# Ranking edges two tiles per pass, offsets by products with diagonals, and attention's second pass moved beside the degree count

### Which function is being tuned?

```python
deg = segment_sum(ones, row, n); dinv = rsqrt(deg); norm = dinv[row] * dinv[col]
def _gcn_conv(x, W, b): 
    h = x @ W
    return segment_sum(h[col] * norm[:, None], row) + b
# GNN: three relu(_gcn_conv) of widths 512, then @ Wfc + bfc
# mix: q, k, v = x @ W_qkv (4 heads of 32); k = softmax over the nodes
#      context = k^T v per head;  out = (q @ context) @ W_out + b_out
xn = layernorm(x)
x = x + gnn(xn, edge_index) + mix(xn)
x = x + ffn(layernorm(x))          # 8 experts, top 2
```

### What does the change do?

- A pass of the ranking takes two tiles: the mask of a pair holds 1 for the edges of its first tile and 1024 for those of its second, so that one scan (in f32) counts both. There are 25 passes, and no count ahead: the scan's last column is the count of both tiles, read per pass.
- The starts of tiles are worked out per group of five pairs, split into two limbs, and spread onto the edges by TensorE: eight products per pair, of the pair's mask (ten buffers, fp16) with diagonals that GpSimd makes from the limbs, summed in four banks over all pairs. VectorE then unpacks the two counts and adds the sums.
- The transposes of `x` and the keys' projections are interleaved with the passes. The keys' projections use one bank.
- Attention's second pass moves into the block `place`, two tiles ahead of each round of degree products. The mixing products that need its result follow the degrees.
- The tables of the slots (`even`, `table`) are computed at the end of the ranking.

```diff
@@ -357,16 +350,12 @@
                        ).then_inc(self.s_negated, 1)
 
     def project(self, pe, t):
-        if t == 0:
-            pe.wait_ge(self.s_negated, 1)
-            pe.wait_ge(self.s_preset, 5)
-            pe.wait_ge(self.s_kept, TILES)
         if t >= 2:
             pe.wait_ge(self.s_split, 2 * (t - 1))
         for c in range(KD):
-            pe.matmul(self.k.bank[4 + t % 2][:, 0:D].rearrange("p (a n) -> p a n", a=2), self.xT(t, c),
+            pe.matmul(self.k.bank[t % 2][:, 0:D].rearrange("p (a n) -> p a n", a=2), self.xT(t, c),
                       self.k.Wqkv[:, c, 1:3, :], start=c == 0, stop=False)
-        pe.matmul(self.k.bank[4 + t % 2][:, 0:P], self.ones, self.negmax, start=False, stop=True
+        pe.matmul(self.k.bank[t % 2][:, 0:P], self.ones, self.negmax, start=False, stop=True
...
@@ -406,6 +391,11 @@
         @block.scalar
         def _(act):
             act.activation(placing.numbers, k.iota[:, :], ACT.Copy).then_inc(placing.s_deg, 1)
+            for i in range(PAIRS):
+                for t in k.context.pair(i):
+                    k.context.split(act, t)
+                placing.loops_by_scalar(act, i)
+            placing.root(act)
             act.wait_ge(s_norm, 1)
             for h in range(HID // DH):
...
-            for i in range(PAIRS):
-                placing.loops_by_scalar(act, i)
-            placing.root(act)
             placing.high(act)
 
         @block.tensor
         def _(pe):
+            k.context.project(pe, 0)
+            for i in range(PAIRS):
+                for t in k.context.pair(i):
+                    if t < TILES - 1:
+                        k.context.project(pe, t + 1)
+                    k.context.sum(pe, t)
+                placing.degree_products(pe, i)
...
-            for i in range(PAIRS):
-                placing.degree_products(pe, i)
             placing.slot_products(pe)
 
         @block.vector
         def _(dve):
-            dve.reciprocal(krec, k.bank[6][:, P:P + 1]).then_inc(s_norm, 1)
-
             for i in range(PAIRS):
                 placing.degree_hots(dve, i)
                 placing.loops_by_vector(dve, i)
             placing.invert(dve)
+            dve.wait_ge(k.context.s_summed, TILES)
+            dve.reciprocal(krec, k.bank[6][:, P:P + 1]).then_inc(s_norm, 1)
             for t in range(TILES):
                 dve.tensor_scalar(k.acc[:, t, 0:D], k.acc[:, t, 0:D], k.dinv[:, t:t + 1], None, ALU.mult
...
+            for q in range(PAIRS):
+                if q % GROUP == 0:
+                    pool.wait_ge(s_limb, q // GROUP + 1)
+                if q >= 2:
+                    pool.wait_ge(s_start, q - 1)
+                for i in range(4):
+                    ins = pool.tensor_scalar(diag[4 * (q % 2) + i], k.ident[:, :],
+                                             limbs[i % 2][:, 2 * q + i // 2:2 * q + i // 2 + 1], None, ALU.mult)
+                ins.then_inc(s_diag, 1)
 
...
+            def count_group(g):
+
+                c, t = slice(GROUP * g, GROUP * (g + 1)), tiles_of(g)
+                link(dve.tensor_copy(fini[:, c], fin[:, c]))
+                link(dve.tensor_scalar(peri[:, t.start:t.stop:2], fini[:, c], RADIX - 1, None, ALU.bitwise_and))
+                link(dve.tensor_scalar(peri[:, t.start + 1:t.stop:2], fini[:, c], 10, None, ALU.logical_shift_right))
+                dve.tensor_copy(per[:, t], peri[:, t]).then_inc(s_per, 1)
+
+            def start_group(g):
+
+                t = tiles_of(g)
+                dve.wait_ge(s_tot, g + 1)
+                link(dve.tensor_scalar(needi[:, t], k.bank[7][:, 16:16 + 2 * GROUP], GRP * P - 1.0, None, ALU.add))
+                link(dve.tensor_scalar(needi[:, t], needi[:, t], SHIFT + GRP.bit_length() - 1, None, ALU.logical_shift_right))
+                link(dve.tensor_copy(groups[:, t], needi[:, t]))
+                link(dve.tensor_tensor_scan(ends[:, t], groups[:, t], zrow[:, 0:2 * GROUP],
+                                            ends[:, t.start - 1:t.start] if g else 0.0, ALU.add, ALU.add))
+                link(dve.tensor_tensor(start[:, t], ends[:, t], groups[:, t], ALU.subtract))
+                link(dve.scalar_tensor_tensor(out=start[:, t], in0=start[:, t], scalar=float(GRP * P), in1=k.bank[7][:, 0:2 * GROUP],
+                                              op0=ALU.mult, op1=ALU.add))
+                link(dve.tensor_copy(starti[:, t], start[:, t]))
+                link(dve.tensor_scalar(needi[:, t], starti[:, t], LOW - 1, None, ALU.bitwise_and))
+                link(dve.tensor_scalar(starti[:, t], starti[:, t], 11, None, ALU.logical_shift_right))
+                link(dve.tensor_copy(limbs[0][:, t], needi[:, t]))
+                dve.tensor_scalar(limbs[1][:, t], starti[:, t], -float(BIAS), float(LOW), ALU.add, ALU.mult
+                                  ).then_inc(s_limb, 1)
+
...
+            link(dve.tensor_scalar(tmp, tmp, 1, None, ALU.bitwise_and))
+            link(dve.tensor_copy(count[0], tmp))
+            link(dve.scalar_tensor_tensor(out=key, in0=hi, scalar=2.0, in1=count[0], op0=ALU.mult, op1=ALU.subtract))
+            dve.drain().then_inc(s_tab, 1)
...
+
+            for q in range(PAIRS):
+                s = q % 2
+                dve.wait_ge(s_mask, q + 1)
+                if q >= 2:
+                    dve.wait_ge(s_pos, 2 * (q - 1))
+                dve.tensor_tensor_scan(count[s], mask[q % 10], zeros, 0.0, ALU.add, ALU.add).then_inc(s_count, 1)
+                dve.wait_ge(s_count, q + 1)
+                if q >= 1:
+                    dve.wait_ge(s_pos, 2 * q)
+                dve.copy_predicated(packs, mask[q % 10].bitcast(U16), count[s]).then_inc(s_pos, 1)
+                dve.tensor_copy(fin[:, q:q + 1], count[s][:, EC - 1:EC]).then_inc(s_pos, 1)
+                if q % 2 == 0 and q >= 4:
+                    context.reduce(dve, (q - 4) // 2)
+                if q % GROUP == 0 and q > 0:
+                    start_group(q // GROUP - 1)
+                if q % GROUP == GROUP - 1:
+                    dve.wait_ge(s_pos, 2 * (q + 1))
+                    count_group(q // GROUP)
+            for q in range(11, context.BLOCKS):
+                context.reduce(dve, q)
             context.maximum(dve)
-            dve.wait_ge(s_tot, 1)
-
...
+            start_group(PAIRS // GROUP - 1)
+
+            link(dve.tensor_copy(tmp, key))
+            link(dve.tensor_scalar(tmp, tmp, 1, None, ALU.bitwise_and))
+            link(dve.tensor_copy(odd, tmp))
+            link(dve.scalar_tensor_tensor(out=first, in0=key, scalar=2.0 * TILES, in1=odd, op0=ALU.is_lt, op1=ALU.is_gt))
+            link(dve.scalar_tensor_tensor(out=second, in0=key, scalar=2.0 * TILES, in1=odd, op0=ALU.is_lt, op1=ALU.mult))
+            link(dve.tensor_copy(tmp, packs))
+            link(dve.tensor_scalar(spot, tmp, RADIX - 1, None, ALU.bitwise_and))
+            link(dve.tensor_scalar(away[0], spot, BIAS * LOW - 1.0, None, ALU.add))
+            link(dve.tensor_scalar(spot, tmp, 10, None, ALU.logical_shift_right))
+            link(dve.tensor_scalar(away[1], spot, BIAS * LOW - 1.0, None, ALU.add))
+            dve.wait_ge(s_start, PAIRS)
+            for i, (at, end) in enumerate(((0, cut), (cut, EC))):
+                link(dve.tensor_tensor(count[0][:, at:end], k.bank[i][:, 0:end - at], away[0][:, at:end], ALU.add))
+                link(dve.scalar_tensor_tensor(out=count[1][:, at:end], in0=k.bank[2 + i][:, 0:end - at], scalar=1.0 / RADIX,
+                                              in1=away[1][:, at:end], op0=ALU.mult, op1=ALU.add))
             dve.wait_ge(context.s_preset, 1)
-            for b in range(TILES):
-                s = b % 2
-                dve.wait_ge(s_mask, b + 1)
...
+            def distance(q):
+                s = q % 2
+                if q >= 2:
+                    act.wait_ge(s_mask, q - 1)
+                act.activation(away[s], key, ACT.Abs, scale=-1.0, bias=k.iota[0:EP, 4 * q + 1:4 * q + 2]).then_inc(s_away, 1)
+
+            def find(q):
+                if q >= 10:
+                    act.wait_ge(s_pos, 2 * (q - 9))
+                    act.wait_ge(s_start, q - 9)
+                act.wait_ge(s_away, q + 1)
+                act.activation(mask[q % 10], away[q % 2], ACT.Relu, scale=1.0 - RADIX, bias=context.radix).then_inc(s_mask, 1)
+            act.wait_ge(s_tab, 1)
+            act.wait_ge(context.s_preset, 6)
+            distance(0)
+            for q in range(PAIRS):
+                if q < PAIRS - 1:
+                    distance(q + 1)
+                if q == 8:
+                    act.wait_ge(s_tab, 2)
+                find(q)
+                for t in range(2 * q, min(2 * q + 2, TILES)):
+                    context.keep(act, t)
             context.negate(act)
-            act.wait_ge(s_tab, 3)
-            distance(0)
-            for b in range(TILES):
-                if b < TILES - 1:
-                    distance(b + 1)
-                find(b)
-                context.split(act, b)
...
```

(198 more changed lines are left out.)

### What did one profiled run look like?

How to read it: one execution, slowest core, us unless ns; L and a number is a source line. 1 busy time by engine, 2 the same in 40 slices (tenths; PEclk the granted TensorE clock), 3 DMA queues, 4 the chain that set the end, 5 groups by cost and what they waited for, 6 DMA issues and landing times. The chain is left out here.

```text
span 4578.3 us, 75140 instructions
## 1 busy us (share of the span) xinstructions
PE 3746.7 (82%) x12439; PEld 1908.8 (42%) x12440; DVE 2813.1 (61%) x5255; ACT 2185.2 (48%) x5907; POOL 2947.0 (64%) x3081
## 2 busy tenths in 40 slices
PE   2653699787877788799999999889999999779993
PEld 1433344344444444333333333334434444346662
DVE  6999888644444444456666666566666666554444
ACT  1566799645444454344444444344554454323331
POOL 0027777677777777577777777677777777544441
PEclk9655799789999999999999999999999999879997
DMA  2000100244444444477777777677777787621115
GB/s 81 1 1 1 57 0 0 69 123 132 129 131 132 129 131 133 123 217 223 221 220 221 222 220 223 180 215 222 222 223 221 222 259 221 185 76 61 61 60 188
DMA packets 274191, 658.92 MB, mean 144 GB/s; under 512 B 62107, under 2 KB 116314, under 8 KB 274108
## 3 DMA queue, kind: packets, MB, share of 16 engines
q0 software_dynamic: 191264, 556.55, 41.3%
q1 hardware_dynamic: 72048, 90.33, 5.8%
q10 hardware_dynamic: 10796, 11.14, 0.7%
HBM read 592.93 MB, written 65.78 MB: 144 GB/s over the span
## 5 line engine op out<-in xcount | busy, mean ns | idle before, releaser
L1222 POOL DMA_INDIRECT sb_work<-feats,sb_index x2424 | 2315.3, 955 | 818.8 <-issue 664.8
L1312 PE MATMUL bank<-sb_work 128*128 128x512 f32 (+1 forms) x4848 | 2095.0, 553 | 277.3 <-DMA sb_work<-feats,sb_index 228.6
L1247 DVE TENSOR_TENSOR sb_acc<-sb_acc,bank 128x512 f32 (+1 forms) x2424 | 1446.2, 597 | 1081.4 <-PE bank L1312 722.1
L1312 PEld LDWEIGHTS bank<-sb_work 128*128 128x128 f32 x4848 | 846.3, 195 | 1333.7 <-DVE sb_acc L1247 640.1
L1359 ACT ACTIVATE sb_work<-sb_iota,sb_slot_row 128x128 f32<-128x128 f32 x2424 | 770.0, 388 | 276.8 <-PE bank L1312 268.3
L1343 ACT ACTIVATE sb_index<-sb_slot_dst 128x8 int32 (+1 forms) x306 | 61.1, 202 | 1058.4 <-PE bank L1312 1048.4
L769 POOL DMA_INDIRECT slots<-sb_work x410 | 398.3, 971 | 130.0 <-issue 121.9
L1042 PE MATMUL bank<-sb_wts,sb_stage 128*128 128x512 f32 (+1 forms) x1176 | 450.7, 527 | 2.2 <-ACT sb_stage L1011 2.2
L1362 ACT ACTIVATE sb_work<-sb_work,sb_ones 128x512 f32<-128x512 f32 x606 | 437.4, 722 | 19.7
L738 PE MATMUL bank<-sb_work 128*128 128x440 f16 x1700 | 330.8, 351 | 33.9 <-DVE sb_work L725 20.0
L1042 PEld LDWEIGHTS bank<-sb_wts,sb_stage 128*128 128x128 f32 x1176 | 226.4, 193 | 202.0 <-issue 187.9
(11 more groups left out here) (267 smaller groups left out, 3208.9 us busy)
## 6 DMA issues: line engine op xcount, KB each, us to landing
sb_work<-feats,sb_index POOLq DMA_INDIRECT x2424, 3.6
feats<-sb_acc SPq DMA_DIRECT2D x98, 256.0 KB, 3.6
sb_work<-results SPq DMA_DIRECT2D x6, 1792.0 KB, 16.8
slots<-sb_work POOLq DMA_INDIRECT x410
feats<-sb_acc SPq DMA_DIRECT2D x1, 6272.0 KB
resid<-sb_mixing SPq DMA_DIRECT2D x49, 128.0 KB, 2.0
sb_stage<-resid SPq DMA_DIRECT2D x49, 128.0 KB
y_rows<-sb_wts SPq DMA_DIRECT2D x49, 128.0 KB
```

Source lines behind the costliest of these rows:

```text
L1222: pool.indirect_dma_start(out=self.ring[:, s, 0:self.width], out_offset=None, in_=k.feats[self.layer][:, :], in_offset=bass.IndirectOffset ...
L1247: dve.tensor_tensor(k.acc[:, bass.ds(t, 1), 0:self.width], k.acc[:, bass.ds(t, 1), 0:self.width], k.bank[j % self.BANKS][:, 0:self.width]. ...
L1312: pe.matmul(k.bank[j % self.BANKS][:, 0:self.width], self.hot[:, j, :], self.ring[:, j, 0:self.width], start=True, stop=True).then_inc(sel ...
```

### What were the times without the change?

| | |
|---|---|
| time, median of 3 runs | 4583.87 us (4580.03 to 4586.6) |
| the profiled execution | 4580.1 us, span 4578.3 us, granted clock 0.924 |
| PE / DVE / ACT / POOL busy | 3746.7 / 2813.1 / 2185.2 / 2947.0 us |
| counts by tile (L535), first and last start | 77.6 to 133.1 us |
| scans (L580), first and last start | 149.2 to 292.9 us |
| degree one-hots (L796), first and last start | 305.4 to 484.7 us |
| slot products (L738), first and last start | 512.0 to 856.5 us |
| indirect writes to slots (L769), first and last start | 306.3 to 835.5 us |

### What did the forecast say?

DVE was taken to bound the ranking, and a ring through ScalarE's and PE's queues the changed degree block: 4583.9 - 78 + 88 = 4594, less a few us for a higher PE clock, gives 4590 us, range 4545 to 4625.

### Faster or slower?

About level: a run takes 0.39% more time than it did.

| | before | changed |
|---|---|---|
| time, median | 4583.81 us (6 runs) | 4601.91 us (6 runs, 4597.72 to 4604.19) |
| ratio | | 1.0039, 95% interval [1.003, 1.0049] |
| ranking ends: degree one-hots begin | 305.4 us | 257.7 us |
| features' scaling begins (degrees are done) | 493.3 us | 510.3 us |
| degree block, between these two | 187.9 us | 252.6 us |

The kernel is 18 us slower. The ranking gives 47.7 us; the degree block takes 64.7 us; the difference, 17 us, is carried unchanged to the last slot product, and makes up nearly all of the 18.1 us between the medians. The two profiled executions lie 23.5 us apart (4578.3 and 4601.8 us), since the stretch behind the last slot product is some 6 us longer in the changed one; no run looks into that.

The account below looks back on a forecast made before the run.

Parts of the forecast that it names:

- its two terms: Ranking, shortened by the change: minus 78 us; degree block, lengthened by attention's second pass: plus 88 us.
- slower: Whole kernel: outcome slower than before, given chance 0.45; the point forecast was 4590 us.
- a ring of waits: Degree block: loop copies, degree products, queued projection, split, next loop copies; 11 us a round, 25 rounds add about 88 us.
- faster: Whole kernel: outcome faster than before, chance 0.39; strongest way was denser PE work keeping the clock high, 4551 us.
- The ring's length: Degree block: 11 us a round with hand-overs, above DVE's 7.3; products 2.94 us, six-matmul projection about 2.1, split 0.53.
- The forecast's other outcome: Degree block: denser PE work keeps the clock high, ring closes in about 9 us (+45 us), net -33 us, 4551 us.
- The ranking: Ranking from 77.6 us to its end: estimated 150 us, for 228 us before, so minus 78 us.
- The terms to which the forecast gives a number: Ranking: counts (57 us) and 24 rounds (about 73) go; small groups 16, ten operations near 1.03 each, PE some 10 added.
- the loss would pass to the aggregation undiminished: Slot products start only after the degree block and last until 856 us, so its addition sets when aggregation starts.

### Why was the prediction right, and where its two terms were off?

It was forecast that the kernel gets slightly slower, 4590 us, since the ranking would save 78 us and the degree block would lose 88 us through a ring of waits. Measured were 4601.9 us, with 47.7 us saved and 64.7 us lost. The sign and the mechanism hold, though "slower" had been given only 0.45, against 0.39 for "faster". Both terms were too large, and their errors of 30 and 23 us mostly cancel: that the time came within 12 us of the forecast is luck. So is in part the sign: with the 78 us saved that were forecast and the 64.7 us that were lost, the kernel would have been 13 us faster.

**The main cause of the slower kernel is the order of TensorE's queue in the degree block, where attention's second pass was moved.** The change puts the projection of the second tile of the next pair behind a pair's degree products; these wait for ScalarE's loop copies, and ScalarE's next loop copies stand behind the split of that very projection. This ring closes in 10.2 us on average, where a round took 7.3 us, and the block takes 252.6 us in place of 187.9. With this move alone made to the kernel before, the block took 252.6 us and the kernel 64 us more. With the changed kernel's projections put ahead of the degree products and nothing else altered, the block took 186.3 us and the kernel 4530.0 us, 50 us less than before the change. With the second pass left out the block took 187.9 us: the load is free, the order costs all of it.

**The ring's length.** It was put at 11 us in each of 25 rounds, with products of 2.94 us at the clock of the degree block before, near 0.57. It was 9.5 to 10.6 us, 10.2 us on average, and the first two rounds were still VectorE's (7.2 and 7.4 us). The 34 products took 2.94 us in about half of the rounds and 1.8 to 2.9 us in the others: TensorE, with more to do per round than in the old degree block, was granted 0.67 to 0.84 of full clock from 260 to 460 us (0.54 to 0.59 in the block before). Even with products of 2.94 us the ring closed in 10.6 us and not 11. The projection behind them is five matmuls and not six, and took 2.3 us (351.32 to 353.58) where 2.1 us were put, but it begins before the last product has ended. The forecast's other outcome was a ring of 9 us by a higher clock and a kernel of 4551 us. The measured ring lies between the two.

**The ranking.** It was put at 150 us from 77.6 us on, and took 180 us. The terms to which the forecast gives a number come to 134 us (228 - 57 - 73 + 16 + 10 + 10); the rest was an allowance, without a figure of its own, for reading the sums and for TensorE's last products. What had no term is the time that GpSimd needs for the diagonals. One takes 0.60 us while VectorE is idle; one that is issued while a scan runs takes 1.93 to 2.17 us (16 of the 100), and one issued during a predicated copy 1.15 to 1.18 us (16 more). A scan in the changed kernel, a diagonal in VectorE's wait ahead of it, and one issued 0.13 us after it began:

```profile
144.40 1.90 DVE L586 TENSOR_TENSOR_SCAN sb_wts<-sb_work 128x835 f32<-128x835 f16 x1 [2.55 <-ACT sb_work L676]
```

```profile
142.21 0.60 POOL L520 TENSOR_SCALAR sb_stage<-sb_ident,sb_wts 128x128 f16<-128x128 f32 x1
```

```profile
144.53 2.17 POOL L520 TENSOR_SCALAR sb_stage<-sb_ident,sb_wts 128x128 f16<-128x128 f32 x1
```

The four diagonals of a pair then take about 3.9 us (4 times 974 ns) and not 2.4 us. In TensorE's queue the products that need them stand ahead of the next transposes; these hold ScalarE's copies (69 us of waiting), and they hold the masks for the scans (28.4 us). The Trainium skill's page "SBUF — State Buffer", section "Who interferes with whom", says that a VectorE instruction with two inputs in SBUF contends with a GpSimd instruction that reads SBUF, and its section "SBUF: two separate sides" that the loser is blocked for the whole instruction. The trace agrees: a scan reads a mask and zeros in SBUF, and each of the 16 diagonals issued during one ended 0.40 to 0.41 us after the scan did, however early it was issued. With the diagonals made by ScalarE the ranking ended 25.9 us earlier and the kernel took 4573.7 us, beside 4579.8 us for the kernel before in the same series. That run shows what it costs to have them on GpSimd; it does not separate the lengthening beside the scans from GpSimd's longer lone time (0.60 us against 0.39 us on ScalarE). Nor is the rest of the shortfall, some 4 to 8 us, isolated. A rival for it is the one bank of the keys' projections: TensorE waited 17.9 us for VectorE to empty it, 13.2 us before the change and 8.4 us with the diagonals on ScalarE.

**What set the end.** That the loss would pass to the aggregation undiminished was right: the slot products began and ended 17 us later, and GpSimd's writes to slots, which began 48 us earlier, had made their last start at 790.2 us, 83 us ahead of them.

### What carries over to other kernels?

When work is moved beside another loop, draw each engine's queue for one round and look for a piece that waits behind something which waits, over another engine, for that piece's own consumer: such a ring costs its full sum even when every engine has room (here VectorE, the busiest, worked 29 of 40 us). The cure was to issue the piece one position earlier, within the buffers already there, and it turned a loss of 18 us into a gain of 50 us. And price each helper op on the engine that it goes to beside what runs there at the same time: a diagonal on GpSimd took 3.2 to 3.6 times its lone time when issued during a two-input scan.

### What did the runs show of the hardware?

- GpSimd's 128x128 product with a scalar took 0.60 us beside an idle VectorE, 1.93 to 2.17 us when issued during a scan (it ended 0.40 us after the scan each time) and 1.15 to 1.18 us when issued during a predicated copy (0.43 us after it). Eight that were issued while VectorE reduced out of a bank kept their 0.60 us. The same on ScalarE took 0.39 us.
- The scan of 835 took the same 1.9 us from an fp16 mask as from a uint16 one (1945 ns median before, 1897 ns after).
- With more work on TensorE in the same 40 us its granted clock was higher: 0.84 with 31.0 us of products, 0.55 with 17.6 us. At 0.55 the 31.0 us would be about 47 us (an estimate from these two rows, if the time goes with the clock), more than the stretch holds. So the higher clock may be what made the added work free; no run tests that.
